# The last four groups in another order: values ahead of finishing operations, and more buffers

**Profile.** The page is one execution under the profiler, slowest core; times in us unless marked ns, Lnnn a source line. Parts: engine busy times, 40 slices in busy tenths (PEclk is TensorE's granted clock), DMA queues, the critical chain, the costliest instruction groups (busy, mean ns, idle before and its releaser), DMA issues.

```text
span 228.0 us, 4912 instructions
## 1 busy us (share of the span) xinstructions
PE 199.1 (87%) x1558; PEld 169.5 (74%) x1558; DVE 154.1 (68%) x760; ACT 112.0 (49%) x244; POOL 157.6 (69%) x124
## 2 busy tenths in 40 slices
PE   0299998799899999999999999999999999989400
PEld 0289896678688899888888888899888888877200
DVE  2658983351576786687777769578649866977970
ACT  6002211335334555565656585476566557587251
POOL 1049869799982899968999579579999225262130
PEclk9999999999999999999999999999999999999855
DMA  6999957912113005162062512102202220104234
GB/s 171 371 430 419 421 231 113 371 75 79 79 16 144 3 0 181 31 195 54 3 181 67 181 26 46 32 19 49 46 3 46 47 48 2 46 4 92 49 78 113
DMA packets 16543, 26.00 MB, mean 114 GB/s; under 512 B 1319, under 2 KB 13277, under 8 KB 16262
## 3 DMA queue, kind: packets, MB, share of 16 engines
q1 hardware_dynamic: 15836, 25.18, 34.7%
q10 hardware_dynamic: 682, 0.51, 0.8%
HBM read 19.77 MB, written 5.92 MB: 113 GB/s over the span
## 4 chain that ended last, share of the span: by engine, by line
PE 75%; POOL 9%; DVE 6%; DMA 4%; issue 2%; ACT 2%; SPq 0%; DVEq 0%; ACTq 0%; POOLq 0%
PE conv L462 36%; PE vr_ps L504 12%; PE first_ps L514 9%; PE outs L531 9%; POOL scaled L382 7%; PE turn L494 4%; DMA rows<-x_windows 3%; PE conv L468 2%; DVE images L818 1%; DVE state L789 1%; DVE state L797 1%; POOL g_low L1090 1%; DMA out<-images 1%; PE second_ps L603 1%; PE turn L603 1%
## 5 line engine op out<-in xcount | busy, mean ns | idle before, releaser
L462 PE MATMUL conv<-scaled,wt 128*128 128x256 f32 (+3 forms) x460 | 116.1, 373 | 9.9 <-DVE scaled L382 9.9
L382 POOL TENSOR_TENSOR scaled<-rows,gam 128x832 f32<-128x832 f32 x60 | 93.9, 1588 | 6.1 <-PE conv L462 6.1
L462 PEld LDWEIGHTS conv<-scaled,wt 128*128 128x128 f32 x460 | 77.2, 193 | 18.0 <-DMA wt<-weight 9.9
L667 ACT ACTIVATE values<-vr_ps,rstd 128x256 f32<-128x256 f32 x78 | 36.9, 474 | 65.6 <-PE vr_ps L504 55.3
L1100 POOL TENSOR_TENSOR rstd<-var,powers 128x8 f32<-128x8 f32 (+2 forms) x20 | 30.4, 1519 | 23.8 <-DVE var L809 23.8
L789 DVE TENSOR_TENSOR state<-first_ps,state 128x128 f32<-128x128 f32 x80 | 23.3, 291 | 31.2 <-PE first_ps L514 26.5
L675 ACT ACTIVATE images<-images,ln_shift,ln_gain 128x128 f32<-128x128 f32 x82 | 38.1, 484 | 7.8 <-DVE ln_shift L857 6.3
L504 PE MATMUL vr_ps<-w_high,g_low 128*128 128x256 f32 x80 | 32.4, 405 | 0.4 <-ACT values L667 0.4
L1090 POOL TENSOR_TENSOR g_low<-g_t,g_high 128x512 fp32r<-128x512 f32 x21 | 26.8, 1276 | 6.9 <-ACT g_high L654 6.9
L778 DVE BATCH_NORM_STATS2 ln_stats<-images 128x6 f32<-128x128 f32 x85 | 23.7, 284 | 6.6 <-ACT images L661 6.5
L514 PEld LDWEIGHTS first_ps<-values 64*128 64x128 f32 x160 | 19.3, 187 | 6.1 <-issue 5.9
(11 more groups left out here) (145 smaller groups left out, 235.9 us busy)
## 6 DMA issues: line engine op xcount, KB each, us to landing
rows<-x_windows SPq DMA_DIRECT2D x13, 864.0 KB, 5.8
out<-images SPq DMA_DIRECT2D x41, 128.0 KB, 2.4
images<-x_rows SPq DMA_DIRECT2D x3, 624.0 KB, 21.4
images<-x_rows SPq DMA_DIRECT2D x1, 1456.0 KB, 13.1
images<-x_rows SPq DMA_DIRECT2D x1, 1248.0 KB, 15.4
images<-x_rows SPq DMA_DIRECT2D x1, 832.0 KB, 19.2
small<-smalls SPq DMA_DIRECT2D x1, 512.0 KB, 8.6
terms<-parked SPq DMA_DIRECT2D x3, 168.0 KB
```

The source lines that it names most:

```text
L382: return eng.tensor_tensor(scaled[:, s, at:at + N], window, gains, ALU.mult)
L462: last = pe.matmul(conv_ps[g % 2][:, at:at + n * B], wt[:, s], scaled[:, s, a % RING:a % RING + n], start=first, stop=(g < EARLY and s == ...
L667: act.activation(values[:, t % VALUE_SLOTS].rearrange("p a e -> p (a e)"), vr_bank(t)[:, 0:2 * E], ACT.Identity, scale=rho_of(t)).then_inc ...
```

**Old kernel.**

| | before |
|---|---|
| median of 3 runs | 229.81 us (229.59 to 229.9) |
| profiled execution | 229.93 us, its span 228.0 us |
| TensorE matmuls busy | 199.1 us (87%) |
| VectorE busy | 154.1 us (68%) |
| ScalarE busy | 112.0 us (49%) |
| GpSimd busy | 157.6 us (69%) |
| wait of ScalarE for a store, 204 to 228 us | 1.3 us, once |
| wait of ScalarE for VectorE's gains and shifts (ln_shift), 204 to 228 us | 6.3 us in 2 waits |
| wait of VectorE for products (first_ps), 204 to 228 us | 1.4 us, once |

**Task.**

```python
h = patches_with_shifts_normed(x) conv W + b            # 64 images, 169 patches, 128 channels
h = concat([cls_tok, h], axis=1)                        # 170 tokens
# attention with a running memory: token t of all images reads what tokens up to t wrote
S = memory0
for t in range(170):
    xt = layernorm(h)[:, t]
    q, k, v = xt @ Wq, xt @ Wk, xt @ Wv
    S = S + 0.01 * einsum('bd,be->de', v, k)
    out[:, t] = einsum('de,be->bd', S, q)
h = h + out
# the feed-forward part adds only to channels 128 and up, which these 128 channels lack
h = h + layernorm(h)
```

**Change tried.** It raises the number of h2 buffers from four to six and of result buffers from three to six. From tile 76 on the value products alternate between banks conv1 and vr_ps instead of vr_ps and turn; the products of group 19 use turn and conv0, those of group 21 conv1; the outputs of group 19 and 20 go to turn and conv0. In each engine's tail the order is changed as the diff shows: ScalarE does fewer finishing operations before the values of tiles 80 to 84 (three instead of eight counting from tile 58), VectorE moves its additions and statistics by one or two states, and GpSimd takes the last first-layernorm power ahead of low of group 21.

```diff
--- before.py
+++ after.py
@@ -43,8 +43,8 @@
 VALUE_SLOTS = 8
 STATE_SLOTS = 8
 H_SLOTS = 5
-H2_SLOTS = 4
-OUT_SLOTS = 3
+H2_SLOTS = 6
+OUT_SLOTS = 6
 PRODUCTS = 3
 TERM_ROWS = PRODUCTS * TOKENS * 2
 
@@ -316,14 +316,14 @@
 
         def out_bank(g):
 
-            return {LAST - 1: conv_ps[0], LAST: conv_ps[1], LAST + 1: vr_ps}.get(g, out_ps)
+            return {LAST - 1: turn_ps, LAST: conv_ps[0], LAST + 1: vr_ps}.get(g, out_ps)
 
         def turn_bank(g):
             return turn_ps if g <= LAST else conv_ps[0]
 
         def vr_bank(t):
 
-            return turn_ps if t >= TAIL + PER_GROUP and t % 2 else vr_ps
+            return conv_ps[1] if t >= TAIL + PER_GROUP and t % 2 == 0 else vr_ps
 
         def rho_of(t):
             return last_rstd[:, t - LAST_TILES[0]:t - LAST_TILES[0] + 1] if t in LAST_TILES else rstd[
@@ -346,8 +346,8 @@
 
             g = t // PER_GROUP
             if g == LAST - 1:
-                return conv_ps[0], conv_ps[1]
-            return (turn_ps, None) if g > LAST else (first_ps, second_ps)
+                return turn_ps, conv_ps[0]
+            return (conv_ps[1], None) if g > LAST else (first_ps, second_ps)
 
         def ln2_col(t):
             return t if t < PER_GROUP else t + 1
@@ -499,7 +499,7 @@
 
                 g, at = t // PER_GROUP, (t % PER_GROUP) * E
                 pe.wait_ge(low_ready, g + 1)
-                pe.wait_ge(vr_ready, tile_no(t) - (2 if t > TAIL + PER_GROUP else 1))
+                pe.wait_ge(vr_ready, tile_no(t) - (2 if t >= TAIL + PER_GROUP else 1))
                 for i, (x, w) in enumerate(((low_of(g), w_high), (high_of(g), w_low), (high_of(g), w_high))):
                     last = pe.matmul(vr_bank(t)[:, 0:2 * E], x[:, at:at + E], w[:], start=(i == 0), stop=(i == 2))
                 last.then_inc(vr_done, 1)
@@ -557,11 +557,10 @@
                 g = TAIL // PER_GROUP
                 turn(LAST)
                 turn(LAST + 1)
+
+                vr(TAIL + 4)
                 pe.wait_ge(state_ready, states_to(TAIL - 1))
                 products(g)
-                vr(TAIL + 4)
-
-                pe.wait_ge(h_ready, LAST + 1)
                 vr(TAIL + 5)
                 pe.wait_ge(h2_ready, tile_no(TAIL - PER_GROUP - 1))
                 reads(g - 1)
@@ -698,26 +697,28 @@
                 if t == finish_step(0):
                     finish_cls()
                 for k in range(TILES):
-                    if finish_step(k) == t:
+                    if finish_step(k) == t < TAIL - 1:
                         finish_next(k)
                 for done, st in GROUP_STEP.items():
                     if st == t:
                         group_out(done)
 
             def tail():
+                values_out(TAIL + 4)
                 rows_out(LAST)
-                values_out(TAIL + 4)
-                high(LAST)
                 rows_out(LAST + 1)
                 values_out(TAIL + 5)
-                high(LAST + 1)
+                high(LAST)
                 values_out(TAIL + 6)
                 values_out(TAIL + 7)
-                for t in range(TAIL - 13, TAIL - 6):
+                high(LAST + 1)
+                for t in range(TAIL - 14, TAIL - 11):
                     finish_next(t)
                 for t in LAST_TILES:
                     values_out(t)
-                for t in range(TAIL - 6, LAST_TILES[0]):
+                for t in range(TAIL - 11, TAIL - 8):
+                    finish_next(t)
+                for t in range(TAIL - 8, LAST_TILES[0]):
                     finish_next(t)
                 finish(TILES - 1).then_inc(result_ready, 1)
                 act.wait_ge(stored[LAST % OUT_SLOTS], 32 * (LAST // OUT_SLOTS))
@@ -915,57 +916,57 @@
                 first_state(TAIL + 2)
                 ln1_stats_of(LAST_TILES[4])
                 second_state(TAIL + 2)
-                ln2_affine(g - 2)
                 ln1_moments(LAST_TILES)
                 first_state(TAIL + 3)
-                add_out(TAIL - 4)
                 ln1_variance(LAST_TILES, last_var[:])
                 second_state(TAIL + 3)
+                ln2_affine(g - 2)
+                add_out(TAIL - 4)
+                first_state(TAIL + 4)
                 add_out(TAIL - 3)
-                first_state(TAIL + 4)
+                second_state(TAIL + 4)
                 add_out(TAIL - 2)
-                second_state(TAIL + 4)
+                first_state(TAIL + 5)
                 add_out(TAIL - 1)
-                first_state(TAIL + 5)
+                second_state(TAIL + 5)
                 ln2_stats_of(TAIL - 4)
-                second_state(TAIL + 5)
+                first_state(TAIL + 6)
                 ln2_stats_of(TAIL - 3)
-                first_state(TAIL + 6)
+                second_state(TAIL + 6)
                 ln2_stats_of(TAIL - 2)
-                second_state(TAIL + 6)
+                first_state(TAIL + 7)
                 ln2_stats_of(TAIL - 1)
-                first_state(TAIL + 7)
+                second_state(TAIL + 7)
                 ln2_moments(g - 1)
-                second_state(TAIL + 7)
                 ln2_variance(g - 1)
+                first_state(LAST_TILES[0])
                 add_out(TAIL)
-                first_state(LAST_TILES[0])
+                second_state(LAST_TILES[0])
                 add_out(TAIL + 1)
-                second_state(LAST_TILES[0])
+                first_state(LAST_TILES[1])
                 add_out(TAIL + 2)
-                first_state(LAST_TILES[1])
+                second_state(LAST_TILES[1])
                 add_out(TAIL + 3)
-                second_state(LAST_TILES[1])
+                first_state(LAST_TILES[2])
+                ln2_affine(g - 1)
+                second_state(LAST_TILES[2])
                 ln2_stats_of(TAIL)
-                first_state(LAST_TILES[2])
+                first_state(LAST_TILES[3])
                 ln2_stats_of(TAIL + 1)
-                second_state(LAST_TILES[2])
+                second_state(LAST_TILES[3])
                 ln2_stats_of(TAIL + 2)
-                first_state(LAST_TILES[3])
+                first_state(LAST_TILES[4])
                 ln2_stats_of(TAIL + 3)
-                second_state(LAST_TILES[3])
-                ln2_affine(g - 1)
-                first_state(LAST_TILES[4])
                 ln2_moments(g)
                 ln2_variance(g)
                 for t in tiles_of(g + 1):
                     add_out(t)
                 group_stats(g + 1)
+                ln2_affine(g)
                 ln2_moments(g + 1)
                 ln2_variance(g + 1)
                 for t in LAST_TILES:
                     add_out(t)
-                ln2_affine(g)
                 for t in LAST_TILES:
                     ln2_stats_of(t)
                 ln2_moments(LAST)
@@ -1117,11 +1118,13 @@
             def tail():
                 ln2_power(LAST - 4)
                 low(LAST)
-                low(LAST + 1)
                 pool.wait_ge(ln1_var_ready, LAST + 2)
                 pool.tensor_tensor(last_rstd[:], last_var[:], powers[:, 0:PER_GROUP + 1], ALU.pow).then_inc(rho_ready, 1)
-                for g in range(LAST - 3, LAST + 1):
-                    ln2_power(g)
+                low(LAST + 1)
+                ln2_power(LAST - 3)
+                ln2_power(LAST - 2)
+                ln2_power(LAST - 1)
+                ln2_power(LAST)
 
             pool.memset(powers[:, 0:9], -0.5)
             pool.memset(powers[:, 9:10], 0.5).then_inc(consts_ready, 1)
```

**Effect.** The edit hardly moved the run time (-0.32%).

The changed kernel takes 229.03 us (median of 7 runs, 229.0 to 229.19) against 229.83 us for the kernel before, timed beside it (7 runs). The ratio is 0.9968 with a 95% interval of 0.9959 to 0.9978: 0.3% faster. The profiled execution is the one of 229.03 us, with a span of 227.2 us against 228.0 us.

A forecast was written before the change was run, and what follows sets the result against it. Two chains were taken to bound the tail: VectorE almost without a gap from 210.35 us, and ScalarE's finishing with SyncE's store issues. -0.55 + 0.53, with perhaps 0.1 from spread final stores, gave 229.7 us, range 229.0 to 230.3.

The forecast's parts named there:

- The gain of the wait: End of the tail: ScalarE's 1.34 us wait for group 18's store goes; SyncE's four issues let 0.55 us be gained.
- The loss on VectorE: Tail on VectorE: reads 0.2 us later plus one more addition, 0.47 us in all at its last variance.
- The sum up to the last issue: End of the tail: 0.55 us won against group 19 finished 0.53 us later, about no change.
- The step that failed: Kernel's end: final stores that are spread out give perhaps 0.1 us.
- The strongest way to be slower: State chain starts a further 0.5 us late, reads waiting for all four additions: 230.3 us; chance of slower 0.20.
- The strongest way to be faster: Values early enough to shorten VectorE's idle 1.44 us win up to 0.8 us; chance of faster 0.36.

The follow-up runs named there:

- the rest of the order alone: Changed kernel with four h2 and three result buffers and group 18's gains and shifts back behind the last additions: 230.35 us, ratio 1.0025.

**Why the time fell inside the range, and what the prediction missed.**

The kernel took 229.03 us, 0.80 less than before; the prediction was 229.7 us, 0.1 less, in a range of 229.0 to 230.3. What is said below to be from the anchor is counted from the start of ScalarE's values of tile 75, the last operation ahead of the changed lists (198.72 us before, 198.45 after).

The rows place 0.57 us of the 0.80 behind SyncE's last issue, and that is the main cause of the outcome. It has two parts. The last store lands 0.21 us sooner behind its issue, since less of ScalarE's own store moves beside it (0.09 MB behind the last issue instead of 0.13), and a pause of 0.41 us in SyncE's list, which had come behind the last landing, now falls into the wait for it (0.36 us). Up to the last issue a gain and a loss of the same size cancel. The gain is the end of one wait: ScalarE had stood 1.34 us ahead of the last two tiles, for a store that still held their result buffer. The loss is a later last variance on VectorE.

Two parts of the change end the wait, each by itself. With six h2 and six result buffers alone the kernel took 228.85 us, with only the gains and shifts of group 18 (the factors of its second layernorm) made earlier 228.97 us, with both and nothing else 228.49 us, against 229.72 to 229.74 before. The rest of the change, the other reordering with its banks, worked against it: alone it took 230.35 us, 0.61 us slower than the kernel before.

- **The gain of the wait, forecast 0.55 us, measured 0.40.** The prediction held that 1.34 us of waiting would not all arrive, since SyncE must issue four stores one after another. So it was: the last issue began 2.43 us behind the first of group 19 before (221.94 and 224.37) and 2.03 us in the changed kernel (222.08 and 224.11), and with the buffers alone, too, the last issue came 0.40 us nearer to the anchor. The four issues took 2.78 us, not the forecast 2.5; the last one alone 0.75 instead of 0.60. Counted as the prediction did, from the end of group 19's finishing to the end of the last issue, the gain was only 0.25 us (3.05 before; 222.06 to 224.86, 2.80, after).
- **The loss on VectorE, forecast 0.47 us at its last variance, measured 0.40.** The last variance came 21.62 us from the anchor instead of 21.22. The path was the one forecast: values came sooner, but TensorE's reads of group 18 waited for VectorE's additions (0.61 us instead of 0.15), so group 20's states began 0.17 us later (forecast 0.2), and one addition more stood behind them. The prediction did not see that making the gains of group 18 earlier also lets VectorE reach its last variance sooner: with that call put back (and the buffers of before) the loss was 0.52, and with that call alone VectorE was 0.15 ahead.
- **The sum up to the last issue, forecast 0.55 won and 0.53 lost.** Group 19's first store was issued 0.41 us later from the anchor, not 0.53, and the two misses cancelled: the last issue began 25.66 us from the anchor, before 25.65. That this part of the forecast came out is in part luck.
- **The step that failed is where the sum stopped.** It ended at the last issue and put "perhaps 0.1" on final stores that are spread out. The last store landed 0.21 us sooner behind the start of its issue (2.64 instead of 2.85 us), though the issue itself took 0.15 us longer. It had shared the transfer engines with the 128 KB of ScalarE's own store, issued 0.2 us ahead of it; with that store left out of the kernel before it landed after 2.38 us, 0.47 us less, and that kernel took 229.22 us. Now ScalarE's store is issued 1.26 us ahead of it (222.85 and 224.11). The Trainium skill, DMA: Bandwidth & Descriptors, section "Issuing engines are not separate DMA queues", says that transfers begun by different engines run on the same 16 engines and interleave; the 0.13 MB of ScalarE's queue beside SyncE's 0.16 MB behind the last issue, and the 0.47 us, agree.
- **A term that was not in it at all:** behind the last landing the span ran on 0.83 us before and 0.47 after. SyncE's list has a pause of 0.41 us at one place in all eight profiles, behind the second instruction after its last issue. With three result buffers that instruction is its wait for the last store, so the pause comes behind the landing; with six, two more waits stand in the list, and the pause comes while the store is still under way. It does not go with ScalarE's wait: in the changed kernel with the buffers of before that wait was gone too, and the pause still lay behind the landing. What makes the pause stays open.
- **The time.** -0.21 and -0.36 at the end make 0.56 us with the 0.01 on the other side; 0.80 were timed. The profiles differ by 0.27 us more, ahead of the changed lists, 0.24 of it where the load of the parked terms landed sooner; with a scatter of 0.48 us over eight profiles at that place I can't say how much of the 0.24 left in the medians is the change's. The time lay 0.03 us inside the low end of the range, with a gain of 0.80 us where about 0.1 was forecast. That it lay inside is luck as much as forecast: 0.57 us came from two places that the sum had put at 0.1 or left out.
- **The strongest way to be slower**, reads that wait for all four additions and 230.3 us, did not come in this kernel, because the wait's end outweighed it; its mechanism did, and its time is nearly that of the rest of the order alone.
- **The strongest way to be faster**, up to 0.8 us, has the measured size by coincidence: it was to come from values that shorten VectorE's idle time of 1.44 us ahead of group 20's states, and that idle time grew to 1.74 us.

**What to carry to other kernels.**

A wait for a store that holds a buffer can be ended by another buffer or by making the stored data ready sooner; look for the one call that delays the data before paying for either with a new order. When an engine is freed earlier, ask which engine its consumer really waits for: here values came 1.24 us sooner, and the reads behind them waited for VectorE's additions. Carry the sum of a kernel's end on through the landing of the last store and to the end of the span: ScalarE's store of 128 KB, issued 0.2 us ahead of SyncE's, cost that one 0.47 us. And when two kernels differ by a few tenths of a microsecond, set their rows side by side at the very end too: a pause that moves can be as large as the effect looked for.

**What the runs showed of the hardware that was not expected.**

From 205 us on, SyncE's issue of a 128 KB store took 0.60 us (595 to 626 ns) in most places, but the last one 0.75 to 0.80 us wherever the issues stood back to back, and 0.60 where a pause lay ahead of the issue before it. In every kernel one issue at about 211 us took longer still, 0.90 to 1.55 us; the rows don't tell why.

The time from the last landing to the end of the span was 0.82 to 0.84 us in five kernels with three result buffers and 0.47 us in three with six. The rows behind SyncE's last issue, of the kernel before and then of the changed one; columns: engine, operation, count, ns min/median/max, first and last start us:

```profile
L451 SPq EVENT_SEMAPHORE  x1: 28/28/28, 225.0 to 225.0; - x1
L452 SPq EVENT_SEMAPHORE  x1: 27/27/27, 227.2 to 227.2; - x1
L147 SPq COMPARE_BRANCH  x1: 32/32/32, 227.7 to 227.7; - x1
```

```profile
L450 SPq EVENT_SEMAPHORE  x2: 17/22/28, 224.9 to 225.0; - x2
L451 SPq EVENT_SEMAPHORE  x1: 28/28/28, 225.4 to 225.4; - x1
L452 SPq EVENT_SEMAPHORE  x1: 28/28/28, 226.8 to 226.8; - x1
L147 SPq COMPARE_BRANCH  x1: 32/32/32, 226.8 to 226.8; - x1
```

The last store landed at 227.22 and 226.75 us, and L452, the wait for it, follows at once in both. Before, SyncE then stood still for 0.41 us ahead of its branch (227.26 to 227.67); after, the branch comes 0.04 us behind the wait, and the same 0.41 us stand between the second wait of L450 and L451 (224.99 to 225.39). The stores that the branch and L451 ask for had landed well before. In all eight profiles the pause is 0.41 us and follows the second instruction behind the last issue. No run changed the number of waits alone, and these rows don't tell what SyncE does in the pause.
